# First attention sequence of a four-layer program: loads by SyncE alone, rows and masks reordered, weights split in more steps

**Profile.** How to read it: one execution, slowest core, us unless ns; L and a number is a source line. 1 busy time by engine, 2 the same in 40 slices (tenths; PEclk the granted TensorE clock), 3 DMA queues, 4 the chain that set the end, 5 groups by cost and what they waited for, 6 DMA issues and landing times.

```text
span 2974.1 us, 60896 instructions
## 1 busy us (share of the span) xinstructions
PE 2875.0 (97%) x20655; PEld 2306.4 (78%) x20655; DVE 2368.3 (80%) x6879; ACT 2164.4 (73%) x5699; POOL 1892.6 (64%) x2484
## 2 busy tenths in 40 slices
PE   7999999999999999999999995999999999999996
PEld 5677777777777777777777774778888888888885
DVE  6878978888888888798798787777777777777775
ACT  5766766776776776676676673677888888888884
POOL 5866866766776776676676684245555555555455
PEclk9999999999999999999999998999999999999998
DMA  2000000000000000000000003000000000000000
GB/s 73 22 9 16 23 9 16 23 9 16 23 8 16 23 8 16 23 9 16 23 9 16 23 29 100 8 8 8 22 19 19 15 15 15 15 15 15 8 15 22
DMA packets 51234, 57.54 MB, mean 19 GB/s; under 512 B 3024, under 2 KB 48608, under 8 KB 50928
## 3 DMA queue, kind: packets, MB, share of 16 engines
q1 hardware_dynamic: 49776, 51.94, 5.4%
q10 hardware_dynamic: 1152, 1.70, 0.2%
HBM read 36.86 MB, written 16.78 MB: 18 GB/s over the span
## 4 chain that ended last, share of the span: by engine, by line
PE 78%; ACT 9%; DVE 5%; issue 4%; POOL 3%; ACTq 0%; DVEq 0%; POOLq 0%
PE pj L299 17%; PE qk L364 9%; PE sc L335 9%; PE v_up L1321 7%; PE qk L379 6%; PE tp L354 5%; PE k L1321 4%; PE sc L354 4%; PE out L1412 3%; PE q L1321 3%; PE down L1412 3%; PE qk L310 3%; ACT b_y L96 2%; PE qk L317 2%; ACT b_ring L1504 2%
## 5 line engine op out<-in xcount | busy, mean ns | idle before, releaser
L719 POOL TENSOR_SCALAR a_ex<-a_ex,a_rc 128x384 f32<-128x384 f32 (+1 forms) x1024 | 535.1, 533 | 376.8 <-DVE a_rc L601 376.8
L488 ACT ACTIVATE a_ex<-a_ex,a_nm 128x384 f32<-128x384 f32 (+1 forms) x1024 | 575.3, 565 | 37.0 <-DVE a_nm L594 27.7
L594 DVE CUSTOM_DVE_ANT_0 a_ex<-sc,a_mask,a_rn 128x384 f32<-128x384 f32 (+1 forms) x1024 | 531.7, 543 | 8.7 <-PE sc L335 8.6
L1853 POOL TENSOR_TENSOR b_alo<-b_ring,b_ahi 128x512 fp32r<-128x512 f32 x128 | 169.4, 1324 | 415.8 <-DVE b_ring L1676 377.1
L494 ACT ACTIVATE a_pt<-tp 128x256 f32<-128x256 f32 (+1 forms) x512 | 222.7, 435 | 289.9 <-PE tp L354 289.9
L703 POOL TENSOR_TENSOR a_qr<-a_ra,a_rb 128x256 f32<-128x256 f32 x512 | 370.1, 734 | 89.7 <-DVE a_rb L576 89.7
L335 PE MATMUL sc<-a_kT,a_qT 64*64 64x256 f32 (+1 forms) x4096 | 307.6, 415 | 0.9 <-DVE a_nm L594 0.9
L364 PE MATMUL qk<-a_pt,a_v 128*64 128x384 f32 (+1 forms) x2048 | 303.9, 439 | 0.6 <-DVE a_pt L606 0.6
L606 DVE COPY a_pt<-sc 128x384 f32<-128x384 f32 (+1 forms) x400 | 203.7, 509 | 91.5 <-PE sc L354 86.2
L364 PEld LDWEIGHTS qk<-a_pt,a_v 128*64 128x64 f32 x2048 | 136.0, 136 | 142.5 <-issue 122.3
L575 DVE TENSOR_TENSOR a_ra<-pj,s_a_rot 128x256 f32<-128x256 f32 x512 | 212.8, 416 | 33.8 <-ACT s_a_sq L473 31.3
(11 more groups left out here) (279 smaller groups left out, 9166.0 us busy)
## 6 DMA issues: line engine op xcount, KB each, us to landing
s_res<-x SPq DMA_DIRECT2D x16, 512.0 KB, 3.9
y<-s_res SPq DMA_DIRECT2D x16, 512.0 KB, 2.9
s_y<-y SPq DMA_DIRECT2D x16, 512.0 KB, 3.9
a_xin<-x SPq DMA_DIRECT2D x15, 512.0 KB, 5.0
out<-b_y SPq DMA_DIRECT2D x15, 512.0 KB, 2.9
a_xin<-wqkv SPq DMA_DIRECT2D x8, 256.0 KB, 3.0
a_raw<-wqkv SPq DMA_DIRECT2D x3, 384.0 KB, 8.5
a_raw<-wqkv ACTq DMA_DIRECT2D x3, 384.0 KB, 12.0
```

Source lines behind the costliest of these rows:

```text
L488: e.activation(ex[h][w][:, 0:width], ex[h][w][:, 0:width], ACT.Exp, bias=nm[:, w, h:h + 1], scale=-1.0, accum_out=rs[:, w, h:h + 1]).then_ ...
L594: e.tensor_tensor_reduce(out=ex[h][w][:, 0:width], in0=SC[w % 2][h][:, 0:width], in1=mem['mask'][:, off:off + width], scale=rn[:, par, 4 * ...
L719: e.tensor_scalar(row, row, 0.0, rc[:, w, h:h + 1], ALU.add, ALU.mult).then_inc(g['exn_pool'], 1)
```

**Timings so far.**

| what | before |
|---|---|
| median of 3 runs | 2974.2 us |
| the profiled execution | 2975.85 us, span 2974.1 us |
| busy PE, DVE, ACT, POOL | 2875.0, 2368.3, 2164.4, 1892.6 us |
| mean granted clock of TensorE | 0.989 |
| PE busy in 0 to 20, 20 to 40, 40 to 60 us | 8.59, 13.85, 17.03 us |
| PE busy in 60 to 80, 80 to 100, 100 to 120, 120 to 140 | 18.94, 18.53, 18.77, 18.93 us |
| PE busy in each 20 us from 140 to 260 | 20.00 us |
| granted clock in 20 to 40 and 40 to 60 | 0.91 and 0.91 |
| six projection matmuls of the chain at 53.56, at 56.97 | 1.92, 1.05 us |

**Task.**

```python
q, k, v = split(x @ w_qkv)                # 16 heads of 64
q, k = l2norm(q) * q_scale, l2norm(k) * k_scale
q, k = rotary(8 * q), rotary(k)           # positions within a window
sim = q_window @ k_three_windows.T        # windows of 128, one before and one after
attn = softmax(where(mask, -max, sim))
x = layernorm(x + (attn @ v) @ w_out)
# then int8 linear, linear attention with gelu, ternary FFN, each with residual and norm
```

**Patch.** SyncE issues both halves of weight pieces 1 to 4; ScalarE issued one half of each. ScalarE evacuates tiles 0 and 1 of pair 1 before the first norms, once the sum over pair 0's squares has been read. The masks, exponentials, reciprocals and softmax of windows 0 and 1 move from ahead of the halves into half (0, 0), behind the rotation of pair 1's tile 3 and, for the reciprocals, behind pair 1's norms. The low parts of pieces 3 and 4 are made in two steps each, and those of w_out in the u = 1 halves of pairs 4 to 7, on GpSimd ahead of its softmax.

```diff
--- before.py
+++ after.py
@@ -211,16 +211,21 @@
             e.activation(whi[:, c, piece_columns(k)], w_raw[c][:, piece_columns(k)],
                 ACT.Copy).then_inc(g['wh_act'], 1)
 
-    def weights_low(e, k, c, event):
-        e.wait_ge(g['wh_act'], DC * k + c + 1)
-        e.tensor_tensor(wlo[:, c, piece_columns(k)], w_raw[c][:, piece_columns(k)],
-            whi[:, c, piece_columns(k)].bitcast(F32), ALU.subtract).then_inc(g[event], 1)
-
-    def pool_weights_low(e, k):
-        weights_low(e, k, 0, 'wl_pool')
-
-    def dve_weights_low(e, k):
-        weights_low(e, k, 1, 'wl_dve')
+    def weights_low(e, k, c, event, part=None):
+        if part != 1:
+            e.wait_ge(g['wh_act'], DC * k + c + 1)
+        cols = piece_columns(k)
+        if part is not None:
+            cols = slice(cols.start + part * 3 * PW, cols.start + (part + 1) * 3 * PW)
+        last = e.tensor_tensor(wlo[:, c, cols], w_raw[c][:, cols], whi[:, c, cols].bitcast(F32), ALU.subtract)
+        if part != 0:
+            last.then_inc(g[event], 1)
+
+    def pool_weights_low(e, k, part=None):
+        weights_low(e, k, 0, 'wl_pool', part)
+
+    def dve_weights_low(e, k, part=None):
+        weights_low(e, k, 1, 'wl_dve', part)
 
     def pool_mask(e):
         e.memset(mem['mask'][:, :], 0.0).then_inc(g['zero_pool'], 1)
@@ -510,6 +515,10 @@
         if u == 0:
             if at.has_pair(1):
                 act_project(e, n + 1, (p + 1) % PAIRS, 3)
+            if n == 0:
+                for k in range(2):
+                    for h in range(2):
+                        act_exp(e, k, k, h)
             if i and spare(i - 1):
                 act_exp(e, i + 1, w + 1, 1)
             if at.has_pair(-1):
@@ -551,8 +560,8 @@
                 act_exp(e, next_i + 1, next_w + 1, 1)
         if at.first and (at.at(0, 0) or at.at(2, 0)):
             act_weights_high(e, 3 + p // 2)
-        if at.first and (at.at(3, 1) or at.at(5, 1)):
-            act_out_weights(e, p // 4)
+        if at.first and (at.at(3, 1) or at.at(6, 0)):
+            act_out_weights(e, p // 6)
         if w1_piece(at) is not None:
             act_next_weights(e, w1_piece(at))
 
@@ -648,10 +657,17 @@
         out = at.at(0, 1) and not at.first
         if u == 0 and at.has_pair(1):
             dve_rotate(e, n + 1, 3)
+        if (n, u) == (0, 0):
+            for k in range(2):
+                for h in range(2):
+                    dve_mask_max(e, k, 0, k, h)
         if u == 0 and i and spare(i - 1):
             dve_reciprocals(e, i + 1, w + 1)
         if u == 0 and at.has_pair(1):
             dve_norms(e, n + 1)
+        if (n, u) == (0, 0):
+            for k in range(2):
+                dve_reciprocals(e, k, k)
         if u == 1 and at.has_pair(2):
             dve_rotate(e, n + 2, 1)
         if ahead:
@@ -690,8 +706,8 @@
             dve_stats(e, at.b - 1, 1, False)
         if at.at(2, 0) and not at.first:
             norm.aggregate(e, at.b - 1)
-        if at.first and (at.at(0, 1) or at.at(2, 1)):
-            dve_weights_low(e, 3 + p // 2)
+        if at.first and p < 4 and (p + u) % 2:
+            dve_weights_low(e, 3 + p // 2, p % 2)
         if not at.first:
             for t, step in enumerate(((5, 0), (6, 0), (7, 0), (7, 1))):
                 if at.at(*step):
@@ -737,6 +753,9 @@
         n, p, u, i, w = (at.pair, at.p, at.u, at.window, at.w)
         if u == 0 and at.has_pair(1):
             pool_rotate(e, n + 1, (p + 1) % 2, 3)
+        if (n, u) == (0, 0):
+            for k in range(2):
+                pool_softmax(e, k, k)
         if u == 0 and i and spare(i - 1):
             pool_softmax(e, i + 1, w + 1)
         if u == 0 and at.has_pair(1):
@@ -747,6 +766,10 @@
             pool_rotate(e, n + 2, p % 2, 1)
         if u == 1 and at.has_pair(-1):
             pool_o_low(e, n - 1, (p - 1) % PAIRS)
+        if at.first and u == 1 and p < 4:
+            pool_weights_low(e, 3 + p // 2, p % 2)
+        if at.first and u == 1 and p >= 4:
+            pool_out_weights(e, (p - 4) // 2, p % 2)
         if at.at(2, 1) and not at.first:
             norm.rstd(e, at.b - 1)
         if at.has_next() and u == 1 and spare(i + 1):
@@ -759,10 +782,6 @@
                 pool_softmax(e, at.next_window + 1, at.next_w + 1)
             if at.has_pair(2):
                 pool_rotate(e, n + 2, p % 2, w)
-        if at.first and (at.at(0, 1) or at.at(2, 1)):
-            pool_weights_low(e, 3 + p // 2)
-        if at.first and p in (4, 6):
-            pool_out_weights(e, p // 6, u)
         if w1_piece(at) is not None:
             pool_next_weights(e, w1_piece(at))
     x_tiles = io['x'].rearrange('(b t p) d -> b p t d', t=TT, p=P)
@@ -791,6 +810,8 @@
                 16)
         for k in range(len(PIECES)):
             dma_piece(e, k, 0)
+            if k:
+                dma_piece(e, k, 1)
             if k == 0:
                 e.dma_start(mem['trig'], io['trig'].rearrange('(t p) k d -> p t k d',
                     p=P)).then_inc(g['trig_in'], 16)
@@ -838,8 +859,6 @@
         pool_k_norm(e, 0, 0)
         for t in range(TT - 1):
             pool_rotate(e, 1, 1, t)
-        for w in range(2):
-            pool_softmax(e, w, w)
         run_halves(e, pool_half)
         norm.rstd(e, B - 1)
 
@@ -849,8 +868,6 @@
         for c, name in enumerate(('q_scale', 'k_scale')):
             e.dma_start(mem['scales'][:, c, :], broadcast_rows(io[name], DH)).then_inc(g['scale_in'], 16)
         e.preload_act_table_set('natural_log_exp_and_others')
-        for k in range(1, len(PIECES)):
-            dma_piece(e, k, 1)
         for k in range(2):
             act_first_x(e, k)
         act_weights_high(e, 0)
@@ -859,13 +876,12 @@
             if t == 1:
                 act_weights_high(e, 1)
         act_weights_high(e, 2)
+        e.wait_ge(g['raw_dve'], 1)
+        for t in range(2):
+            act_project(e, 1, 1, t)
         act_norms(e, 0, 0)
-        for t in range(TT - 1):
-            act_project(e, 1, 1, t)
+        act_project(e, 1, 1, 2)
         act_k_evacuate(e, 0, 0)
-        for w in range(2):
-            for h in range(2):
-                act_exp(e, w, w, h)
         run_halves(e, act_half)
         act_o_evacuate(e, B * PAIRS - 1, PAIRS - 1)
         for t in range(TT - 1):
@@ -888,11 +904,6 @@
         dve_weights_low(e, 2)
         dve_rotate(e, 1, 2)
         e.wait_ge(g['mask_pool'], 2)
-        for w in range(2):
-            for h in range(2):
-                dve_mask_max(e, w, 0, w, h)
-        for w in range(2):
-            dve_reciprocals(e, w, w)
         run_halves(e, dve_half)
         dve_last_o_low(e)
         for k in range(2):
```

**Outcome.** New time over old: 0.9972, so close to no change.

The kernel after takes 2966.26 us (median of 9 runs, 2963.35 to 2968.17), beside 2974.21 us of the kernel before in the same comparison; the ratio is 0.9972 (95% interval 0.9963 to 0.9981), so it is 8.0 us faster. The profiled execution took 2968.17 us with a span of 2966.4 us, 7.7 us under that of before.

A forecast was written before the change was run, and what follows sets the result against it. TensorE was taken to be fed late rather than busy in the first sequence, without a gap after 140 us. Terms: 3.9 + 0.9 + 1.3 + 1.5 + 1.5 + 0.8 - 2.5 = 7.4 us, so 2966.8 us; range 2961.5 to 2972.

The forecast's parts named there:

- the later gaps: Smaller TensorE gaps later in the first sequence, after the wait at 52.10: 0.8 us gained.
- the wait for the next sequence's rows: Step (1, 1): ScalarE's copy of the next sequence's first rows also waits for GpSimd, 0.5 us lost.
- The loads: Start: with weight load issues on SyncE, projections start near 9.6 us instead of 13.46, about 3.9 us saved.
- Pair 1's rows ahead of the norms: Pair 1: VectorE rotates about 0.9 us earlier, shortening the 2.57 us wait at 26.23.
- The masks behind the rotation: Rotating tile 3 before the first masks shortens the 2.31 us wait at 34.94, counted as 1.3 us.
- The low parts ahead of the softmax: GpSimd's 1.76 us subtraction leaves the path between softmax and rotation ahead of the 2.46 us wait at 52.10: 1.5 us.
- The clock: After the waits at 34.94 and 52.10, six projections took 1.92 us rather than 1.05; closing the gaps gives 1.5 us.
- The other new wait: Step (3, 0): GpSimd's copy of the third attention output waits for piece 4's second half, delaying two softmaxes: 2 us lost.
- Slower: Chance 0.05; strongest way: late table and pieces 1, 2, plus two new waits with clock drops costing 10 us: 2981 us.

**Why the prediction was right in its total, and where its steps missed.**

The change made the kernel 8.0 us faster (2966.26 us), and 7.4 us faster was forecast (2966.8). The direction and the places hold. The closeness of the total is luck: two terms missed by about 3 us each, the later gaps (0.8 forecast, 3.9 measured) and the wait for the next sequence's rows (0.5 and 3.2), two more by 1.2 each, and the misses cancel. Except for the timed medians, the figures below are read from one profiled execution of each kernel. A lead is how much earlier than in the kernel before TensorE starts to transpose a pair's queries; pairs count from 0, and step (p, u) is half u of pair p.

**The main cause.** TensorE got its operands earlier in the first sequence. It stands 8.1 us ahead once that sequence is over, and, bound by its own work from there on, 8.4 us at the last pair of the attention. Of the 8.1, 3.0 are there at the first projection, which starts at 10.48 us instead of 13.46 because ScalarE no longer issues four loads (7.52 us) ahead of its first copy. The other 5.1 us come behind it. TensorE's waits for GpSimd's rotation fell from 8.7 us in five to 0.8 us in two. Against that a wait of 3.0 us is new, and so are some short ones. With the low parts of the weights put back where they were, 2.7 of the 5.1 remained in the trace, and four waits for the rotation (6.4 us) were back; the timed medians of those two kernels, 2967.05 and 2966.26, do not tell them apart.

**The loads: mechanism right, mis-sized.** 3.9 us were forecast, for a start of the projections at 9.6; 2.98 were had. Piece 0 of the weights was ready for ScalarE at 8.3 and not 7.5: the loads moved at 162 GB/s up to 10 us and at 390 from 10 to 16, where the forecast reckoned with 300. In seven executions with these loads the start lay between 9.36 and 11.67, 3.2 us ahead of before on average. That the rotary table had slack was wrong: it landed at 12.13 us, VectorE sat idle for it for 1.79 us, and its product ended at 13.42, 0.04 us ahead of the first rotation. That cost nothing here, as the rotation leads by 2.95 us, but an earlier start would have met the table: with the loads moved alone the projections started at 9.78 us and the first rotation only at 13.65, 2.76 us ahead. That kernel took 2971.76 us (2.65 us ahead at pair 18). The Trainium skill ("DMA: Bandwidth & Descriptors", section "Issuing engines are not separate DMA queues") says that transfers from several issuing engines interleave on the same DMA engines, and that using more issuers saves only the issuing time. The traces agree as far as they go: with SyncE alone the table landed 9.8 us behind its issue, and 10.5 with two issuers, and both kernels' transfers ran at a similar rate from 10 to 16 us (390 and 364 GB/s) and were all but over at 18 us. The issuing time, small as a rule by that section, was 7.52 us here, on the engine that everything waited for.

**Pair 1's rows ahead of the norms: about right, the exact size open.** 0.9 us were forecast. The first scores start 14.68 us behind the first projection instead of 15.66, so 0.98 us; in the five executions with the new order it was 14.2 to 14.7. With this order alone put back the kernel took 2968.57 us, and a fall of the clock in its trace made the loss 2.3 us at the next pair, so that run does not give the price of the order by itself.

**The masks behind the rotation: the old wait went, new ones took its place.** 1.3 us were forecast. The 2.31 us wait went, and 1.8 us were gained at pair 1's queries, but 0.75 and 0.99 us of new waits, for the softmax and the keys, took 1.7 back. That the lead fell by only 0.6 us there is owed to the clock, which in before was low behind the old wait: before took 3.50 us from these queries to the keys, without a wait, and the kernel after 4.11 with 1.74 of waits, so 1.1 us less for the same work. With the masks alone put back the wait and the fall were back, and the lead at the end of the sequence was 0.5 us smaller, 0.8 without the start.

**The low parts ahead of the softmax: the gain was undersized.** 1.5 us at pair 2 and 0.8 for the later gaps were forecast. With pieces 3 and 4 split in two steps and ahead of GpSimd's softmax, the wait at pair 2 fell by 2.1 us, and the waits of 1.89, 1.13 and 0.92 us at pairs 4, 6 and 8 went entirely: 3.9 us and not 0.8. With the low parts put back, the waits at pairs 2, 4, 6 and 8 were back (6.4 us). The forecast had read those gaps from the idle share of 20 us stretches and not from the query transpositions.

**The clock: undersized, and in part chance.** 1.5 us were forecast for two falls that would not come (at pairs 1 and 2). The kernel after shows a granted clock of 1.00 up to the end of the first sequence, where before had 0.53 in 35 to 38 us and 0.50 in 53 to 55.5. From pair 2's queries to its next scores it takes 4.25 us where before took 5.85: 1.6 us for that fall alone, and 1.1 for the one at pair 1. But with the loads moved alone the wait of 2.46 us at pair 2 was still there and the clock held behind it, which gave the same 1.6 us. So this gain is not sure to belong to the closed gap.

**The next sequence's rows: the step that failed.** 0.5 us were forecast for ScalarE's wait in step (1, 1), where it copies the next sequence's first rows over the raw copy of the weights. It was 3.06 us for ScalarE and 2.96 for TensorE, as the second half of piece 3 stands on GpSimd behind a rotation, and behind 1.26 us of low part of the attention output. With both halves of GpSimd's part of piece 3 done one step earlier the kernel took 2961.56 us, and 3.3 us more were gained behind the start. The other new wait, for VectorE's half of piece 4, was forecast at 2 us and cost 1.8 (the lead fell from 7.7 us at pair 4 to 5.9 at pair 5). With both cured the kernel took 2960.33 us, 3.6 us more were gained behind the start, so the second cure added only 0.3. By the traces the change as made leaves 3.3 to 3.6 us behind, and by the medians of four runs each 4.7 to 5.9, with intervals that still overlap with that of the change.

In sum: 3.0 at the start, 1.0 by the rows, 0.1 by the masks and 1.1 of clock there, 2.1 at pair 2, 1.6 of clock behind it, less 3.2 for the next sequence's rows, 3.9 for the later gaps and less 1.8 for the third attention output make 7.8 of the 8.1 us.

**Slower did not come.** It needed one queue to deliver late and the two new waits to bring the clock down each time. The queue was not late (the table landed 9.8 us behind its issue, and 10.5 before); the new waits came, and in the profiled execution of the change the clock held through both. With pair 1's rows put back it fell behind the very same wait.

**What to carry to other kernels.**

Before moving a step to fill a gap, list who waits for it: the buffers that lie over its operands count as much as its readers. Here the half step was placed rightly for TensorE's next transposition and one step too late for the copy that reuses its memory, and that took back 3.3 us of some 6 that the placement is worth when in time (8.5 us gained behind the start, against 2.7 without it). Four DMA issues held a compute engine for 7.5 us here and nothing waited behind them when an idle one took them over, so look at who issues ahead of the first useful instruction.

**What the runs showed of the hardware.**

The same wait may or may not bring TensorE's clock down. Behind 2.96 us the next projection matmul took 0.42 us in one execution (granted clock 1.00) and 0.67 in another (0.53); behind 2.53 us the clock fell and behind 2.57 us it did not; behind 2.46 us it fell in the kernel before and held with the loads moved alone, and behind 1.89 us it was the other way round. Where two traces can be compared, a fall cost 1.1, 1.3, 1.6 and 2.9 us, as much as most terms of the sum. The Trainium skill ("TensorE: Matmul & The Clock Gate", section "What's actually happening") says of the start of a kernel that the point at which the clock goes up varies from run to run. These traces agree: the last projection matmul at 0.5 us or more started 2.7 to 5.3 us behind the first one in the eight executions. One profiled execution is then a poor judge of a term of 1 us: of two kernels whose medians differ by 2.3 us, the traces stood 6 us apart.

A small instruction of VectorE can be held by GpSimd. VectorE's `TENSOR_SCALAR` on 128x16 stands ahead of each pair's norms. In the change, that of the first pair runs beside GpSimd's subtraction, and that of the next with GpSimd idle:

```profile
19.70 1.82 POOL L220 TENSOR_TENSOR a_wlo<-a_raw,a_whi 128x768 fp32r<-128x768 f32 x1
...
20.08 1.47 DVE L593 TENSOR_SCALAR a_ss<-a_ss 128x16 f32<-128x16 f32 x1
```

```profile
29.71 0.17 DVE L593 TENSOR_SCALAR a_ss<-a_ss 128x16 f32<-128x16 f32 x1
```

1.47 us beside the subtraction and 0.17 without; VectorE's ended 0.03 us after GpSimd's, and the norms waited for it. The change itself takes the neighbour away from the third pair's. With the low parts put back, and then in the change:

```profile
43.86 1.80 POOL L220 TENSOR_TENSOR a_wlo<-a_raw,a_whi 128x768 fp32r<-128x768 f32 x1
...
44.57 1.12 DVE L593 TENSOR_SCALAR a_ss<-a_ss 128x16 f32<-128x16 f32 x1
```

```profile
44.71 0.17 DVE L593 TENSOR_SCALAR a_ss<-a_ss 128x16 f32<-128x16 f32 x1
```

It took 1.12 us where the subtraction stood beside it, again ending 0.03 us after it, and 0.17 where the subtraction had moved. So moving the low parts freed 0.95 us of VectorE there too; whether TensorE gained by that is not shown. The Trainium skill ("SBUF — State Buffer", section "Who interferes with whom") says that the two share a port pair that one holds for a whole instruction while the other blocks, and names `tensor_scalar` among those that may take it. The rows agree with that; that it is the port and nothing else, no run here shows.
